# Turning x between the halves of v, b ahead of S3, and the weight copies a turn earlier

## The chip, the cores and the metric

One core of one Trainium2 chip runs the kernel. The metric is the time of one execution on the device in microseconds (us); lower is better.

## What is computed

Two sequences of 2048 rows with 256 columns pass through one layer: an attention-like block with running sums, then a mixture of 16 experts with four picked per token, and a shared expert.

```python
def _L0_attn_ref(x, w_qkv, w_swiglu, w_out):
    qkv = _rms(x) @ w_qkv.T
    q, k, v = jnp.split(qkv, 3, axis=-1)
    q, k = _rms(q), _rms(k)
    w = jnp.exp(k)
    kv_cum = jnp.cumsum(w * v, axis=1)
    w_cum = jnp.cumsum(w, axis=1)
    y = jax.nn.sigmoid(q) * (kv_cum / (w_cum + 1e-06))
    u, g = jnp.split(y @ w_swiglu.T, 2, axis=-1)
    return x + u * jax.nn.silu(g) @ w_out.T
...
x = x + _L0_attn_ref(_layernorm(x, axis=-1), ...)
x = x + _L0_ffn_ref(_layernorm(x, axis=-1), ...)
```

`_L0_ffn_ref` takes softmax and top-4 of `x @ gate_w.T`, adds the four experts' `silu(g) * u @ down` by their shares, and adds a shared expert of 704 hidden columns, scaled by a sigmoid.

## The kernel before

All products are made of three 32-bit ones: an operand is split in a high part (hi, rounded) and a low part (lo, the rest), and `three` (line 507) adds hi*hi, hi*lo and lo*hi in one bank of PSUM.

**Turns.** The 4096 tokens go in eight chunks of 512. One turn of the dense part works on three chunks at once: the *front* of chunk c (attention's hidden tiles S0 to S7, the output product W), the *shared* expert of chunk c - 1 (G5, G0 to G4, the down products D0 and D1, the routing) and *next*, the first part of chunk c + 1 (its norm, "b", k, q, v). `steps` (line 393) runs the turns pre, first, six steady ones in a loop, tail and last. After them come the routed experts (from line 707 on TensorE), which the change leaves as they are.

**Queues.** Each engine's program is written out in order in its `turn_`, and semaphores by `Signal` tie them. TensorE's order in a steady turn (lines 607 to 659) is: x, that is, the transposes of the normed rows xn2 of the chunk before (`turn_columns`, line 557); G5 with the router, G0 to G4; D0, D1; S0 to S3; b, the transposes of the next chunk's normed rows; k and q; S4 to S7; stat (square sums over partitions); W0 (tiles of 128 tokens 0 and 1), W1 (tiles 2 and 3); v. `FRONT_A = 4` (line 139) says how many S come ahead of b. Products of 512 columns are twelve per S, G, k, q or v; W0 and W1 have 48 of 256 columns each.

**The ring.** TensorE writes into three pairs of PSUM banks in turn (`FILLS`, line 140, is the order). `bank_pair` (line 514) waits until the pair's last content, three events back, has been read.

**VectorE around the turn's end** (lines 1339 to 1367): scale k and q; result 0 (`result`, line 1249: add W0 to the residual res, statistics of the rows x1, variance plus epsilon); two of the four scans that sum exp(k) along the tokens (`scans`, line 1230); `rows_normed(0)` (xn2 of tiles 0 and 1, line 1266); the other scans; result 1; `rows_normed(1)`. At the start of the following turn it splits x into feat_hi and feat_lo (`split_lo`, line 989). Between a result and its normed rows POOL raises the variance to the power -0.5 (line 1489). POOL also issues 16 scatters of routed rows per turn (`scatter`, line 1518): one each behind S5 and S6, four ahead of the first power, three between the powers, seven behind them.

**VectorE around b**: in the loop of line 1312 it multiplies S0 to S3 by their gates (`product`, line 1033) and does a piece of the routing behind each: rank behind S0, `route_slots` behind S2, `route_odds` behind S3. Then it splits b (feat_lo, line 1000), behind ScalarE's feat_hi (line 792), and `route_shares` follows. In the first turn it lowers three pieces of the weights (`lower_weights`, line 1139) behind S0, S1 and S2.

**SP** issues the loads and stores. In the first turn: xin for the next chunk (line 440), the store of x1 (line 469, behind the statistics of result 1), then `weight_rows` (line 423), the copies of the experts' weights into rows within memory, and padding rows. In each steady turn the load of xin comes first.

Of the kernel before, what the change touches and what calls it, by code (L numbers as in the profile page):

```python
# [138 lines left out]
FRONT_A = 4  # L139
FILLS = ["x", *SHARED_UP, "D0", "D1", *FRONT_UP[:FRONT_A], "b", "k", "q", *FRONT_UP[FRONT_A:], "stat", "W0", "W1", "v"]  # L140
# [4 lines left out]
def build(nc, x, w1, w_up, w_down, out, xn2_rows, acc, ids, picked):  # L145
# [4 lines left out]
    with ctx:  # L150
# [120 lines left out]
        pair_full = Signal(sem("pair_full"), [*FRONT_UP, "W0", "W1"], ["x", *SHARED_UP, "D0", "D1"],  # L271
# [3 lines left out]
        pair_done = Signal(sem("pair_done"), [*FRONT_UP, "W0", "W1"], ["x", *SHARED_UP], ["b"],  # L275
                           order=[e for e in FILLS if e not in ("stat", "D0", "D1", "k", "q", "v")])
        norm1 = Signal(sem("norm1"), (), (), ["stats", "aggr", "ve", "u0", "u1", "ue", "scale", "b"])
        norm2 = Signal(sem("norm2"), [f"{e}{w}" for w in range(2) for e in ("stats", "aggr", "ve", "xn2_")])
# [6 lines left out]
        x_top = Signal(sem("x_top"), (), ["hi0", "lo0", "hi1"])  # L285
# [119 lines left out]
        def _(sp):  # L405
# [29 lines left out]
            def turn_(turn):  # L435
# [35 lines left out]
                if turn.kind == "first":  # L471
                    sp.dma_start(sum_a[TOKENS:TOKENS + P, :], padrow[:, 0:D]).then_inc(zero_out, 16)
                    weight_rows()
                    sp.dma_start(listed[E * SPAN:LISTED, :].rearrange("(e p) d -> p e d", p=P),
                                 padrow[:, :].unsqueeze(1).to_broadcast([P, E, XW])).then_inc(pad_out, 16)
# [30 lines left out]
        def _(pe):  # L506
# [30 lines left out]
            def down(turn, events, w0, hidden, late):  # L537
# [3 lines left out]
                for fs in (range(n - late), range(n - late, n)):  # L541
                    for event, first in events:
                        if fs[0] == 0:
                            pair[event] = bank_pair(turn, event)
                        for h, t in enumerate((first, first + 1)):
                            for i in fs:
                                f = int(hidden[i][1:])
                                if t == 0:

                                    pe.wait_ge(*hid_low.at(turn, hidden[i]))  # L550
                                mm = three(ring[:, pair[event], h, 0:D],
                                           (hid_hi[:, f, t * P:(t + 1) * P], hid_lo[:, f, t * P:(t + 1) * P]),
                                           (whi_c(w0 + f * D, D), wlo_c(w0 + f * D, D)), i == 0, i == n - 1)
# [3 lines left out]
            def turn_columns(turn, event, rows, ready):  # L557
                s = bank_pair(turn, event)
                for w in range(2):
                    pe.wait_ge(*ready[w])  # L560
                    for k in range(KD):
                        for t in range(2 * w, 2 * w + 2):
                            mm = pe.transpose(ring[:, s, k, t * P:(t + 1) * P], rows[:, t, k * P:(k + 1) * P], ident[:, :])
# [5 lines left out]
            def turn_(turn):  # L569
                def shared_up(*which):  # L570
                    for i in which:
                        f = int(SHARED_UP[i][1:])
                        proj(turn, SHARED_UP[i], (SG0 + SIP + f * P, SG0 + f * P), 2 * SIP, feat_hi, feat_lo)

                def shared_up_with_router():

                    f, s = ST - 1, bank_pair(turn, SHARED_UP[0])
                    for k in range(KD):
                        pe.wait_ge(*(pair_done.at(turn, "x") if k else x_top.at(turn, "lo0")))
                        for h, c in enumerate((SG0 + SIP + f * P, SG0 + f * P)):  # L580
                            mm = three(ring[:, s, h, :], (whi_c(c + k * 2 * SIP, P), wlo_c(c + k * 2 * SIP, P)),
                                       (feat_hi[:, k, :], feat_lo[:, k, :]), k == 0, k == KD - 1)
# [24 lines left out]
                if turn.shared:  # L607
                    turn_columns(turn, "x", xn2, [norm2.before(turn, f"xn2_{w}") for w in range(2)])
                if turn.shared:
# [16 lines left out]
                    down(turn, (("D0", 0), ("D1", 2)), SD0, SHARED_UP, late=2)  # L626
# [8 lines left out]
                if turn.next:  # L635

                    turn_columns(turn, "b", bnorm, [norm1.at(turn, "b")] * 2)
# [5 lines left out]
                if turn.front:  # L643
                    front_up(*range(FRONT_A, FT))
# [110 lines left out]
        def _(act):  # L755
# [41 lines left out]
            def turn_(turn):  # L797
# [77 lines left out]
                if turn.next:  # L875
                    turned(turn, "b")

# [24 lines left out]
                if turn.front:  # L902
                    hidden(turn, FRONT_UP[FRONT_A:], between, log_table)
# [72 lines left out]
        def _(dve):  # L976
# [12 lines left out]
            def split_lo(turn, event):  # L989
                if event == "x":  # L990

                    dve.wait_ge(*pair_full.at(turn, "x"))
                    for k in range(KD):
                        V.tensor_copy(feat_hi[:, k, :], ring[:, slot_of(turn, "x"), k, :]).then_inc(*x_top.did(turn, f"hi{k}"))
                        dve.wait_ge(*x_top.at(turn, f"hi{k}"))
                        V.tensor_tensor(feat_lo[:, k, :], ring[:, slot_of(turn, "x"), k, :], feat_hi[:, k, :].bitcast(F32),
# [207 lines left out]
            ROUTING = [(route_rank,), (), (route_slots,), (route_odds,)]  # L1204

            def turn_(turn):
# [10 lines left out]
                if turn.shared:  # L1217
                    split_lo(turn, "x")
# [29 lines left out]

                def result(w):

                    dve.wait_ge(*pair_full.at(turn, f"W{w}"))
                    V.tensor_tensor(x1[:, 2 * w:2 * w + 2, :], res[:, 2 * w:2 * w + 2, :],
                                    ring[:, slot_of(turn, f"W{w}"), :, 0:D], ALU.add).then_inc(*pair_done.did(turn, f"W{w}"))
                    dve.wait_ge(*pair_done.at(turn, f"W{w}"))
                    for t in range(2 * w, 2 * w + 2):
# [3 lines left out]
                    for t in range(2 * w, 2 * w + 2):  # L1259
# [3 lines left out]
                    V.tensor_scalar(sc2[:, 0, 2 * w:2 * w + 2], mv2[:, 2 * w:2 * w + 2, 1], LN_EPS, None, ALU.add  # L1263
                                    ).then_inc(*norm2.did(turn, f"ve{w}"))

                def rows_normed(w):
                    dve.wait_ge(*pows.at(turn, ("n2a", "n2b")[w]))
                    for t in range(2 * w, 2 * w + 2):
# [42 lines left out]
                if turn.front:  # L1311
                    for f in range(FRONT_A):
# [6 lines left out]
                        if turn.kind == "first" and f + 3 < len(PIECES):  # L1319
                            lower_weights([f + 3])  # L1320
# [7 lines left out]
                if turn.front and turn.shared:  # L1328
                    route_shares(turn)
                if turn.next:  # L1330
# [261 lines left out]
```

## Time and profile before

| what | us |
|---|---|
| median of 3 runs (1122.78 to 1123.37) | 1122.97 |
| the profiled execution, its own time | 1129.45 |
| its span, first to last instruction | 1127.7 |
| TensorE (PE) busy | 912.7 (81%) |
| VectorE (DVE) busy | 712.8 (63%) |
| POOL busy | 559.4 (50%) |
| ScalarE (ACT) busy | 511.9 (45%) |

Busy time counts the instructions of an engine, without its waits. The terms of a sum are taken from the profiled execution and so are set against 1129.45; the median of the runs is 6.5 us lower. A timeline row has the start, the length, the engine and line, what is written and read, and in brackets how long the engine stood idle before it and who ended that. Matmuls overlap, so the step from one start to the next tells their cost, not the length shown.

### The profile page before, as it was taken

Reading aid. Unit: us, or ns where it says so; the run is one execution under the profiler, and the core shown is the slowest. Engines: PE = TensorE matmul, PEld = TensorE weight load, DVE = VectorE, ACT = ScalarE, POOL = GpSimd, SP = SyncE. Lnnn points to the kernel's source line nnn. Section 1 sums busy time; section 2 is a strip of 40 time slices with the busy share of each in tenths; the row PEclk is TensorE's granted clock in tenths of the full one; section 3 lists DMA queues with packets and bytes.
Section 4 is the critical chain, followed back from the end, with each engine's and each line's share of the span. In section 5 each row is a group of like instructions: output and inputs, shape, how many; then the busy total and the mean of one; then the engine's idle time right before and its main releaser. Section 6 shows DMA issues by size and latency. Waiting matters only on the chain.

```text
span 1127.7 us, 20769 instructions
## 1 busy us (share of the span) xinstructions
PE 912.7 (81%) x5376; PEld 812.0 (72%) x5377; DVE 712.8 (63%) x1802; ACT 511.9 (45%) x1087; POOL 559.4 (50%) x463
## 2 busy tenths in 40 slices
PE   3279948898898899889889897727999999999930
PEld 2168836786787787778778786516999989999930
DVE  4755734684783883783883863775776767767723
ACT  3545414444445345345345331544655556656520
POOL 2042212733733743643634637382776767777740
PEclk9689968998999999898999998867999999999975
DMA  6000950210210210210210204394877777777759
GB/s 246 19 1 14 315 170 1 103 37 5 97 37 10 92 37 16 87 37 16 87 37 21 82 19 174 136 334 104 131 133 128 130 129 125 133 125 130 120 126 363
DMA packets 78480, 115.78 MB, mean 103 GB/s; under 512 B 8784, under 2 KB 66256, under 8 KB 78064
## 3 DMA queue, kind: packets, MB, share of 16 engines
q1 hardware_dynamic: 50368, 73.28, 20.2%
q0 software_dynamic: 26928, 37.90, 18.9%
q10 hardware_dynamic: 1152, 4.19, 0.9%
q8 instruction: 17, 0.28, 0.1%
q14 instruction: 15, 0.12, 0.0%
HBM read 59.51 MB, written 65.27 MB: 111 GB/s over the span
## 4 chain that ended last, share of the span: by engine, by line
PE 33%; issue 32%; POOL 23%; DMA 6%; DVE 2%; ACT 2%; SPq 1%; POOLq 0%; DVEq 0%; ACTq 0%
PE ring L511 20%; POOL listed L1521 11%; POOL hid_lo L1463 10%; PE scr L511 5%; PE ring L671 2%; DMA part<-sum_b 2%; PE ring L688 1%; PE scr L703 1%; PE scr L704 1%; DMA sum_a<-ysb,put_now 1%; PE ring L689 1%; DMA listed<-xrow,slot_u 1%; POOL sc L1489 1%; SPq L500 1%; DMA wraw<-w 1%
## 5 line engine op out<-in xcount | busy, mean ns | idle before, releaser
L1463 POOL TENSOR_TENSOR hid_lo<-hid,hid_hi 128x512 fp32r<-128x512 f32 x112 | 151.3, 1351 | 280.5 <-ACT hid_hi L773 280.0
L511 PE MATMUL ring<-feat_hi,whi 128*128 128x512 f32 x288 | 130.2, 452 | 57.0 <-DVE feat_lo L1000 37.2
L1521 POOL DMA_INDIRECT listed<-xrow,slot_u x128 | 143.6, 1122 | 37.1 <-issue 36.8
L1533 POOL DMA_INDIRECT sum_a<-ysb,put_now x72 | 112.3, 1560 | 78.3 <-ACT ysb L941 49.1
L1047 DVE TENSOR_TENSOR hid<-gate,ring 128x512 f32<-128x512 f32 x112 | 76.0, 679 | 97.9 <-ACT gate L780 94.9
L780 ACT ACTIVATE gate<-ring 128x512 f32<-128x512 f32 x112 | 67.2, 600 | 144.8 <-PE ring L511 144.6
L511 PE MATMUL ring<-whi,hid_hi 128*128 128x256 f32 x448 | 126.9, 283 | 1.7 <-POOL hid_lo L1463 1.7
L511 PE MATMUL ring<-whi,hid_lo 128*128 128x256 f32 x448 | 126.7, 283 | 0.0
L511 PE MATMUL ring<-wlo,hid_hi 128*128 128x256 f32 x448 | 126.7, 283 | 0.0
L1533 POOL DMA_INDIRECT sum_b<-ysb,put_now x72 | 112.1, 1556 | 27.5 <-DMA sum_b<-ysb,put_now 16.0
L511 PE MATMUL ring<-feat_lo,whi 128*128 128x512 f32 x288 | 124.8, 433 | 0.0
L511 PE MATMUL ring<-feat_hi,wlo 128*128 128x512 f32 x288 | 124.0, 431 | 0.0
L511 PE MATMUL ring<-y_hi,whi 128*128 128x512 f32 x256 | 102.4, 400 | 19.1 <-issue 19.1
L511 PEld LDWEIGHTS ring<-feat_hi,whi 128*128 128x128 f32 x288 | 62.4, 217 | 75.4 <-DVE feat_lo L1000 36.3
L511 PE MATMUL ring<-ew_hi,xt_hi 128*128 x288 | 100.5, 349 | 8.5 <-issue 8.5
L511 PE MATMUL ring<-y_lo,whi 128*128 128x512 f32 x256 | 101.4, 396 | 0.0
L511 PE MATMUL ring<-y_hi,wlo 128*128 128x512 f32 x256 | 101.1, 395 | 0.0
L511 PE MATMUL ring<-ew_hi,xt_lo 128*128 x288 | 94.1, 327 | 0.0
L511 PE MATMUL ring<-ew_lo,xt_hi 128*128 x288 | 93.9, 326 | 0.0
L511 PEld LDWEIGHTS ring<-whi,hid_hi 128*128 128x128 f32 x448 | 85.9, 192 | 2.7 <-POOL hid_lo L1463 2.1
L773 ACT CAST hid_hi<-hid 128x512 fp32r<-128x512 f32 x112 | 68.6, 613 | 40.2 <-DVE hid L1047 40.2
L511 PEld LDWEIGHTS ring<-wlo,hid_hi 128*128 128x128 f32 x448 | 85.9, 192 | 0.7
(207 smaller groups left out, 2272.0 us busy)
## 6 DMA issues: line engine op xcount, KB each, us to landing
xg<-listed SPq DMA_DIRECT2D x144, 144.0 KB
eraw<-w_rows SPq DMA_DIRECT2D x16, 608.0 KB, 9.8
w_rows<-w_up SPq DMA_DIRECT2D x1, 5632.0 KB, 22.4
xin<-x SPq DMA_DIRECT2D x8, 512.0 KB, 3.5
sum_b<-x SPq DMA_DIRECT2D x8, 512.0 KB, 3.2
sum_a<-xn SPq DMA_DIRECT2D x8, 512.0 KB, 2.9
part<-sum_a SPq DMA_DIRECT2D x8, 512.0 KB, 12.6
part<-sum_b SPq DMA_DIRECT2D x8, 512.0 KB, 14.1
```

The lines of the kernel that those rows point to most:

```text
L500: sp.dma_start(part[:, n, i, :], s[0:TOKENS, :].rearrange("(p i n) d -> i p (n d)", p=P, i=JOIN)[i]).then_inc(part_in[i], 16)
L511: mm = pe.matmul(out, lhs[a], rhs[b], start=first and n == 0, stop=last and n == 2)
L671: mm = pe.transpose(ring[:, 0, b, k * P:(k + 1) * P], xg[:, at, k * P:(k + 1) * P], ident[:, :])
L688: pe.transpose(ring[:, 2, b, 0:P], eh[:, b, 0:P], ident[:, :])
L689: mm = pe.transpose(ring[0:TWICE, 2, b, P:2 * P], eh[:, b, P:P + TWICE], ident[:, :])
L703: pe.matmul(scr[:, b, 0:D], ht_hi[0:TWICE, b, P:2 * P], ew_hi[0:TWICE, to], start=False, stop=False)
L773: nc.scalar.copy(hid_hi[:, f, :], hid[:, every.index(event) % 2, :]).then_inc(*hid_top.did(turn, event))
L780: nc.scalar.activation(gate[:, i % 2, :], ring[:, slot_of(turn, event), 1, :], ACT.Silu).then_inc(*silu.did(turn, event))
L1047: V.tensor_tensor(hid[:, i % 2, :], gate[:, i % 2, :], ring[:, slot_of(turn, event), 0, :], ALU.mult).then_inc(*pair_done.did(turn, event))
L1463: G.tensor_tensor(hid_lo[:, f, :], hid[:, silu.events[turn.kind].index(event) % 2, :], hid_hi[:, f, :].bitcast(F32), ALU.subtract).then_in ...
L1521: G.indirect_dma_start(out=listed, out_offset=bass.IndirectOffsetOnAxis(ap=slot_u[:, i:i + 1], axis=0), in_=xrow[:, i % TT, :], in_offset= ...
L1533: G.indirect_dma_start(out=sums[j % SUMS], out_offset=bass.IndirectOffsetOnAxis(ap=put_now[:, at:at + 1], axis=0), in_=ysb[:, j, :], in_of ...
```

## The change

Five things move, and the arithmetic stays.

- **TensorE, end of the turn.** W0 and W1 write their two tiles side by side into one bank (`apart_by=D`). v is made in two halves (`values`), and x of this turn's chunk is turned between them, no longer at the start of the next turn.
- **VectorE, end of the turn.** All scans come first, then both results, both halves of the normed rows, and the split of x, now into y_hi and y_lo; the shared products read those.
- **b.** `FRONT_A` is 3 and `FRONT_B` 4: b is turned behind S2, and S3 comes between b and k. VectorE splits b ahead of the odds and of S3's product; in the first turn the three pieces of weights are lowered behind b.
- **POOL.** Seven scatters come ahead of the first power, none between the powers.
- **SP, first turn.** The copies of the weights and the padding rows are issued right behind the load of xin, ahead of the store of x1.

```diff
-FRONT_A = 4
-FILLS = ["x", *SHARED_UP, "D0", "D1", *FRONT_UP[:FRONT_A], "b", "k", "q", *FRONT_UP[FRONT_A:], "stat", "W0", "W1", "v"]
+FRONT_A, FRONT_B = 3, 4
+FILLS = [*SHARED_UP, "D0", "D1", *FRONT_UP[:FRONT_A], "b", *FRONT_UP[FRONT_A:FRONT_B], "k", "q", *FRONT_UP[FRONT_B:],
+         "stat", "W0", "W1", "x", "v"]
+PARTS = [range(0, 2), range(2, TT)]
...
+                if turn.kind == "first":
+                    sp.dma_start(sum_a[TOKENS:TOKENS + P, :], padrow[:, 0:D]).then_inc(zero_out, 16)
+                    weight_rows()
+                    sp.dma_start(listed[E * SPAN:LISTED, :].rearrange("(e p) d -> p e d", p=P),
+                                 padrow[:, :].unsqueeze(1).to_broadcast([P, E, XW])).then_inc(pad_out, 16)
+
                 def store_acc():
...
-                if turn.kind == "first":
-                    sp.dma_start(sum_a[TOKENS:TOKENS + P, :], padrow[:, 0:D]).then_inc(zero_out, 16)
-                    weight_rows()
...
-                        for h, t in enumerate((first, first + 1)):
+                        for t in tiles:
+                            h, at = divmod((t - tiles[0]) * apart_by, CHUNK)
...
-                                mm = three(ring[:, pair[event], h, 0:D],
+                                mm = three(ring[:, pair[event], h, at:at + D],
...
-                    down(turn, (("W0", 0),), WO0, FRONT_UP, late=1)
-                    down(turn, (("W1", 2),), WO0, FRONT_UP, late=1)
+                    for w, tiles in enumerate(PARTS):
+                        down(turn, ((f"W{w}", tiles),), WO0, FRONT_UP, late=1, apart_by=D)
+
+                def values(h, s):
+
+                    for k in range(KD):
+                        at = QKV0 + 2 * D + h * P + k * 3 * D
+                        mm = three(ring[:, s, h, :], (whi_c(at, P), wlo_c(at, P)), (feat_hi[:, k, :], feat_lo[:, k, :]),
+                                   k == 0, k == KD - 1)
+                    return mm
                 if turn.next:
-                    proj(turn, "v", (QKV0 + 2 * D, QKV0 + 2 * D + P), 3 * D, feat_hi, feat_lo)
+                    v_pair = bank_pair(turn, "v")
+                    values(0, v_pair)
+                if turn.front:
+                    turn_columns(turn, "x", xn2, [norm2.at(turn, f"xn2_{w}") for w in range(len(PARTS))])
+                if turn.next:
+                    values(1, v_pair).then_inc(*pair_full.did(turn, "v"))
...
-            ROUTING = [(route_rank,), (), (route_slots,), (route_odds,)]
+            ROUTING = [(route_rank,), (), (route_slots,)]
...
-                if turn.shared:
-                    split_lo(turn, "x")
...
                 if turn.next:
                     split_lo(turn, "b")
                 if turn.front and turn.shared:
+                    route_odds(turn)
+                if turn.front:
+                    for f in range(FRONT_A, FRONT_B):
+                        product(turn, f"S{f}")
+                if turn.front and turn.shared:
                     route_shares(turn)
...
-                if turn.next:
-                    scans(wsum, ksb, wend, "wsum", early_rows)
-                else:
-                    early_rows()
+                    scans(wsum, ksb, wend, "wsum", lambda: None)
                 if turn.front:
-                    result(1)
-                    rows_normed(1)
+
+                    if turn.kind != "first":
+                        dve.wait_ge(x1_out, (turn.t + 1) * 16 if turn.kind == "steady" else (CHUNKS - 1) * 16)
+                    dve.wait_ge(*res_done.at(turn, "res"))
+                    for w in range(len(PARTS)):
+                        result(w)
...
+                    for w in range(len(PARTS)):
+                        rows_normed(w)
+                    split_lo(turn, "x")
...
-                        scatter(2, 6)
+                        scatter(2, 9)
```

VectorE in the steady turn, from the slots of the routing (slot_f, slot_u) to the split of b (feat_lo); hid is a product with its gate, rt and total belong to the odds and shares. Register work is left out. Before:

```order
L1115 TENSOR_REDUCE slot_f<-rt 128x16
L1119 CAST slot_u<-slot_f 128x16
L1047 TENSOR_TENSOR hid<-gate,ring 128x512
L1124 SCALAR_TENSOR_TENSOR rt<-odds,rt 128x64
L1126 TENSOR_SCALAR rt<-odds 128x64
L1127 RECIPROCAL rt<-rt 128x64
L1128 TENSOR_TENSOR rt<-rt 128x64
L1000 TENSOR_TENSOR feat_lo<-ring,feat_hi 128x1024
L1132 TENSOR_REDUCE total<-rt 128x4
```

and in the change:

```order
L1137 TENSOR_REDUCE slot_f<-rt 128x16
L1141 CAST slot_u<-slot_f 128x16
L1022 TENSOR_TENSOR feat_lo<-ring,feat_hi 128x1024
L1146 SCALAR_TENSOR_TENSOR rt<-odds,rt 128x64
L1148 TENSOR_SCALAR rt<-odds 128x64
L1149 RECIPROCAL rt<-rt 128x64
L1150 TENSOR_TENSOR rt<-rt 128x64
L1069 TENSOR_TENSOR hid<-gate,ring 128x512
L1154 TENSOR_REDUCE total<-rt 128x4
```

The split of b now stands ahead of the odds and of the product of S3.

VectorE at the turn's end: qsb is the scaled q, wsum the scans, x the sum of residual and W (`result`), xn the normed rows. Before:

```order
L1341 TENSOR_TENSOR qsb<-qsb,bnorm 128x1024
L1252 TENSOR_TENSOR x<-res,ring 128x512
L1256 BN_STATS st<-x 128x6 x2
L1260 BN_AGGR mv<-st 128x2 x2
L1263 TENSOR_SCALAR sc<-mv 128x2
L1233 SCALAR_TENSOR_TENSOR wsum<-ones_row,wend,ksb 128x256 x2
L1269 TENSOR_SCALAR xn<-x,mv,sc 128x256 x2
L1233 SCALAR_TENSOR_TENSOR wsum<-ones_row,wend,ksb 128x256 x2
L1239 COPY wend<-wsum 128x4
L1252 TENSOR_TENSOR x<-res,ring 128x512
```

and in the change:

```order
L1373 TENSOR_TENSOR qsb<-qsb,bnorm 128x1024
L1253 SCALAR_TENSOR_TENSOR wsum<-ones_row,wend,ksb 128x256 x4
L1259 COPY wend<-wsum 128x4
L1276 TENSOR_TENSOR x<-res,ring 128x512
L1281 BN_STATS st<-x 128x6 x2
L1285 BN_AGGR mv<-st 128x2 x2
L1288 TENSOR_SCALAR sc<-mv 128x2
L1276 TENSOR_TENSOR x<-res,ring 128x512
```

All four scans stand ahead of the first result; the second follows at once, and both normed halves behind it.

TensorE at the turn's end: the last products of v (from feat_hi and feat_lo), the loop's branch, the transposes of xn and the first shared product. Before:

```order
L511 MATMUL ring<-feat_hi,whi 128x512
L511 MATMUL ring<-feat_lo,whi 128x512
L511 MATMUL ring<-feat_hi,wlo 128x512
L396 COMPARE_AND_BRANCH
L563 MATMUL ring<-ident,xn 128x128 x8
```

and in the change:

```order
L514 MATMUL ring<-feat_hi,wlo 128x512
L568 MATMUL ring<-ident,xn 128x128 x4
L568 MATMUL ring<-ident,xn 128x128 x4
L514 MATMUL ring<-feat_hi,whi 128x512
L514 MATMUL ring<-feat_lo,whi 128x512
L514 MATMUL ring<-feat_hi,wlo 128x512
L398 COMPARE_AND_BRANCH
L514 MATMUL ring<-y_hi,whi 128x512
```

The transposes now stand in this turn, with six products of v behind them, and the first shared product reads y_hi.

## Rows read from the trace of the kernel before

**Rows 1.** Waits of TensorE over the whole run: us in total, times, longest us.

```profile
engine line waited for: us in total, times, longest us
PE ring L511 <- DVE feat_lo L1000: 37.2, 8, 7.1
...
PE scr L592 <- DVE selb L1087: 16.0, 2, 15.5
```

**Rows 2.** Timeline of TensorE, first shared product of the first two steady turns.

```profile
start us, us, engine line op out<-in xcount [idle before <-releaser]
115.05 0.79 PE L511 MATMUL ring<-feat_hi,whi 128*128 128x512 f32 x1 [1.51 <-DVE feat_lo L996]
...
216.38 0.50 PE L511 MATMUL ring<-feat_hi,whi 128*128 128x512 f32 x1 [1.51 <-DVE feat_lo L996]
```

**Rows 3.** Timeline of TensorE, end of the third steady turn.

```profile
373.55 0.40 PE L511 MATMUL ring<-feat_hi,whi 128*128 128x512 f32 x1
...
376.31 0.60 PE L563 MATMUL ring<-ident,xn 128*128 128x128 f32 x4
379.15 0.66 PE L563 MATMUL ring<-ident,xn 128*128 128x128 f32 x4 [2.25 <-DVE xn L1269]
381.32 0.79 PE L511 MATMUL ring<-feat_hi,whi 128*128 128x512 f32 x1 [1.51 <-DVE feat_lo L996]
```

**Rows 4.** Timeline of VectorE, the same turn's end.

```profile
371.93 1.39 DVE L1233 TENSOR_TENSOR_SCAN wsum<-ones_row,wend,ksb 128x256 f32<-128x256 f32 x2
...
375.41 0.69 DVE L1252 TENSOR_TENSOR x<-res,ring 128x512 f32<-128x512 f32 x1
...
378.28 0.82 DVE L1269 TENSOR_SCALAR xn<-x,mv,sc 128x256 f32<-128x256 f32 x2 [0.84 <-POOL sc L1489]
```

**Rows 5.** Timeline of POOL, the same turn's end.

```profile
366.48 0.99 POOL L1521 DMA_INDIRECT listed<-xrow,slot_u  x1 [0.16 <-issue]
...
372.23 0.97 POOL L1489 TENSOR_TENSOR sc<-sc,power 128x2 f32<-128x2 f32 x1
...
377.52 0.72 POOL L1489 TENSOR_TENSOR sc<-sc,power 128x2 f32<-128x2 f32 x1 [0.21 <-DVE sc L1263]
```

**Rows 6.** Timeline of TensorE, from b to S4 in the fourth steady turn.

```profile
419.50 1.04 PE L563 MATMUL ring<-ident,bnorm 128*128 128x128 f32 x8
425.16 0.79 PE L511 MATMUL ring<-feat_hi,whi 128*128 128x512 f32 x1 [4.63 <-DVE feat_lo L1000]
...
432.31 0.39 PE L511 MATMUL ring<-y_hi,whi 128*128 128x512 f32 x1
```

**Rows 7.** Timeline of VectorE and ScalarE, the same place.

```profile
417.61 0.69 DVE L1047 TENSOR_TENSOR hid<-gate,ring 128x512 f32<-128x512 f32 x1 [2.15 <-ACT gate L780]
...
421.00 0.69 DVE L1047 TENSOR_TENSOR hid<-gate,ring 128x512 f32<-128x512 f32 x1
...
422.25 1.01 ACT L792 CAST feat_hi<-ring 128x1024 fp32r<-128x1024 f32 x1
...
423.81 1.22 DVE L1000 TENSOR_TENSOR feat_lo<-ring,feat_hi 128x1024 fp32r<-128x1024 f32 x1
```

**Rows 8.** Busy time and granted clock (PEclk) behind the ends of three waits of TensorE.

```profile
core 0: us, PE busy (x) PEld busy (x) DVE busy (x) ACT busy (x) POOL busy (x), PEclk, DMA share, GB/s
381.00:384.00 3.00, 2.68 (x6) 2.15 (x7) 2.96 (x5) 0.00 (x0) 2.39 (x3) 0.50 0.41 147
425.20:428.40 3.20, 3.20 (x8) 2.53 (x9) 0.65 (x4) 0.00 (x0) 0.00 (x0) 0.50 0.00 0
712.00:715.40 3.40, 3.00 (x12) 2.17 (x12) 3.24 (x9) 3.33 (x5) 1.30 (x1) 1.00 0.00 0
```

**Rows 9.** Timeline of TensorE, a wait in the last turn.

```profile
712.40 0.50 PE L511 MATMUL ring<-feat_hi,whi 128*128 128x512 f32 x1 [1.85 <-DVE hid L1047]
```

**Rows 10.** Timeline of SP and VectorE, the copies and the load behind them.

```profile
44.15 0.38 SPq L440 DMA_DIRECT2D xin<-x  x1
...
111.72 0.97 SPq L426 DMA_DIRECT2D w_rows<-w_up  x1
...
157.20 1.41 DVE L1008 BATCH_NORM_STATS2 st<-xin 128x6 f32<-128x256 f32 x4 [17.93 <-DMA xin<-x]
```

**Rows 11.** Timeline of TensorE and ScalarE, b in the first turn.

```profile
68.40 1.50 ACT L760 CAST whi<-wraw 128x1536 fp32r<-128x1536 f32 x1
...
77.14 0.79 PE L511 MATMUL ring<-feat_hi,whi 128*128 128x512 f32 x1 [7.12 <-DVE feat_lo L1000]
```

More of the change, by code:

```diff
@@ L572, in shared_up @@
                         f = int(SHARED_UP[i][1:])
-                        proj(turn, SHARED_UP[i], (SG0 + SIP + f * P, SG0 + f * P), 2 * SIP, feat_hi, feat_lo)
+                        proj(turn, SHARED_UP[i], (SG0 + SIP + f * P, SG0 + f * P), 2 * SIP, y_hi, y_lo)
                 def shared_up_with_router():
@@ L578, in shared_up_with_router @@
                     for k in range(KD):
-                        pe.wait_ge(*(pair_done.at(turn, "x") if k else x_top.at(turn, "lo0")))
+                        pe.wait_ge(*(pair_done.before(turn, "x") if k else x_top.before(turn, "lo0")))
                         for h, c in enumerate((SG0 + SIP + f * P, SG0 + f * P)):
                             mm = three(ring[:, s, h, :], (whi_c(c + k * 2 * SIP, P), wlo_c(c + k * 2 * SIP, P)),
-                                       (feat_hi[:, k, :], feat_lo[:, k, :]), k == 0, k == KD - 1)
+                                       (y_hi[:, k, :], y_lo[:, k, :]), k == 0, k == KD - 1)
                     mm.then_inc(*pair_full.did(turn, SHARED_UP[0]))
@@ L625, in turn_ @@
                         shared_up(5)
-                    down(turn, (("D0", 0), ("D1", 2)), SD0, SHARED_UP, late=2)
+                    down(turn, (("D0", range(0, 2)), ("D1", range(2, TT))), SD0, SHARED_UP, late=2, apart_by=CHUNK)
                 if turn.front:
@@ L643, in turn_ @@
                 if turn.front:
-                    front_up(*range(FRONT_A, FT))
+                    front_up(*range(FRONT_B, FT))
                 if turn.next:
@@ L876, in turn_ @@
                     turned(turn, "b")
+                if turn.front:
+                    hidden(turn, FRONT_UP[FRONT_A:FRONT_B], between)
+                if turn.next:
                     def take(part, to):
@@ L902, in turn_ @@
                 if turn.front:
-                    hidden(turn, FRONT_UP[FRONT_A:], between, log_table)
+                    hidden(turn, FRONT_UP[FRONT_B:], between, log_table)
                 else:
@@ L1335, in turn_ @@
                 if turn.front:
-                    for f in range(FRONT_A, FT):
+                    for f in range(FRONT_B, FT):
                         product(turn, f"S{f}")
+                        if turn.kind == "first" and f < FRONT_B + 2:
+                            lower_weights([f])
                 if turn.next:
@@ L1485, in turn_ @@
                     if turn.shared:
-                        scatter(2, 6)
+                        scatter(2, 9)
                     for w, event in enumerate(("n2a", "n2b")):
                         pool.wait_ge(*norm2.at(turn, f"ve{w}"))
-                        G.tensor_tensor(sc2[:, 1, 2 * w:2 * w + 2], sc2[:, 0, 2 * w:2 * w + 2], power[:, 2 * w:2 * w + 2], ALU.pow
-                                        ).then_inc(*pows.did(turn, event))
-                        if turn.shared and not w:
-                            scatter(6, 9)
+                        t0, t1 = PARTS[w][0], PARTS[w][-1] + 1
+                        G.tensor_tensor(sc2[:, 1, t0:t1], sc2[:, 0, t0:t1], power[:, t0:t1], ALU.pow).then_inc(*pows.did(turn, event))
                     if turn.next:
```

68 lines of the change are left out of this document (33 added, 35 removed).

## The prediction, made before the changed kernel had run

> **What bounds the kernel now.** Eight chunks first pass through the dense part, one per turn; the routed experts behind it are not touched by this change. In the dense part TensorE has most of the work, so I listed first what TensorE waits for. Two entries matter [rows 1]: 37.2 us in eight waits for feat_lo of line 1000 (the split of the next chunk's turned rows "b"), and 16.0 us for selb, of which one wait alone is 15.5.
>
> Then I took the length of a turn from the start of its first shared product [rows 2, 3]: the first steady turn lasts 216.38 - 115.05 = 101.3 us, the two after it (381.32 - 216.38) / 2 = 82.5 each. So one turn is 18.9 us too long, and it is the one with the wait of 15.5.
>
> Its cause is in the transfers. SP issues the copies of the expert weights at 111.72, behind the first turn, and the first steady turn's load of xin is queued behind them on SP: VectorE waits 17.93 us for it, until 157.20 [rows 10]. selb comes later in VectorE's order, and TensorE needs selb.
>
> In an ordinary turn TensorE stands twice. Behind the turning of b it waits 4.63 us, and the 24 products of k and q then need 432.31 - 425.16 = 7.15 us [rows 6] because the granted clock is 0.50, the 1.2 GHz level [rows 8]. At full speed 12 such products take 376.31 - 373.55 = 2.76 us [rows 3], so 24 take 5.52: the fall of the clock costs 1.63. At the turn's end it waits 2.25 us for the normed rows xn and 1.51 for the split of x [rows 3], and the clock falls again [rows 8].
>
> **The change part by part.**
>
> *Copies of the weights, moved on SP from behind the first turn's x1 store to the turn's start.* From 111.72 to the landing of the load behind them at 157.20 they take 45.5 us [rows 10]. Begun behind the first turn's own xin load, issued at 44.15, they end near 90. What SP has queued behind them now is the x1 store of the first turn, which it issued just before 111.72 and which waits for statistics of that time: it loses nothing. The xin load of the first steady turn then finds an empty queue, like those of the later turns. The turn becomes an ordinary one: **18.9 us** gained, with the clock's share in it. The least this could bring is 0 (the queue is late anyway), the most 18.9.
>
> *S3 put between the turning of b and k.* FRONT_A falls from 4 to 3. I follow one turn. VectorE multiplies S2 at 417.61, then computes the slots until 420.97, where S3's product now begins at 421.00 [rows 7]. Before, S3's product and the odds came next, and the split of b only at 423.81. Now the split comes right behind the slots. Is feat_hi ready? S2's product ends at 418.3. In the present order feat_hi starts 0.56 behind the end of S3's product (421.69 to 422.25, hid_hi lies between) and takes 1.01; so 418.3 + 0.56 + 1.01 = 419.9: yes. The split is done at 420.97 + 1.22, and k starts 0.13 later, as it does now (423.81 + 1.22 to 425.16): 422.32 in place of 425.16. S3 is done by then: b is turned one S earlier (12 products, 2.76 us), and S3 takes just that time, so TensorE still ends this piece at 420.5 (419.50 + 1.04) and idles 1.8 us, not 4.63. The gain is **2.84** per turn, six turns, **17.0 us**. What is late next: the odds (2.1 us, 421.69 to 423.81) and S3's product on VectorE, until 425.0. S4 reuses S3's pair behind k and q, at 427.8, and ScalarE's square of k waits for k, full at 425.1: no cost.
>
> The clock behind the shorter idle time: the nearest row is a wait of 1.85 us in the last turn [rows 9], and there the granted clock stayed at 1.00 for the products behind it [rows 8]. Behind the 4.63 us it fell to 0.50. 1.8 is near the first. I take no fall: 6 x 1.63 = **9.8 us**; the other end is 0.
>
> *A rule beside it.* The Trainium skill, page "TensorE: Matmul & The Clock Gate", section "What's actually happening", says the ramp's penalty is under 1% of a typical kernel's span and should not be fitted. Here it does not agree with the rows: 1.63 us behind 14 waits is 22.8 us, 2.0% of 1127.7. By the page the 14 would cost at most 11.3, b's six at most 4.8, and the sum would end near 1078.
>
> *The first turn's b.* There TensorE waits 7.12 us, to 77.14, and ScalarE's last weight piece runs 68.40 to 69.90 [rows 11]. VectorE's lowering of three pieces moves behind the split. Then the same 0.56, 1.01, 1.22 and 0.13 follow ScalarE: k at 72.8, 4.3 us earlier. **4.3 us**. I assume that the clock still falls here. The lowered pieces are needed at W0, behind k, q and four S. The bound below is the cover by S3, 2.76.
>
> *The end of the turn.* Results 0 and 1 now follow all scans, and x is turned between the halves of v. I follow the chain. A result takes 378.28 - 0.84 - 375.41 = 2.03 [rows 4]. VectorE is free for the scans where result 0 began, at 371.93 - 2.03 = 369.9; four scans are two pairs of 1.39, and the end copy some 0.1, so result 0 begins at 372.8 and result 1 ends at 376.9, against 377.44 now. But POOL now issues seven scatters before the first power. Four took 372.23 - 366.48 = 5.75, 1.44 each [rows 5]; seven end at 376.5, the powers of 0.97 and 0.72 at 377.5 and 378.2. The normed rows take 0.75 each, so both halves are ready near 379.1: exactly the present time (378.28 + 0.82). The split follows as now, and the next shared product starts at 381.32 as now. TensorE reads v's first half at 373.6, which needs W0's pair read by VectorE (372.8 + 0.69): no cost. It then idles about 2.8 us, turns x and fills the split's 1.5 us with v's second half. So the idle time is the same, placed otherwise, and I expect the clock to fall as now. **0**. Bounds: +0.5 per turn gained if the scatters are quicker (VectorE's 376.9 then decides), and 1.63 if the clock does not fall.
>
> Two tiles in one bank, the read of 512 columns in one piece and y_hi/y_lo as home of x: the products are as many, the read has 128x512 elements as before (0.69 [rows 4]), and y is written again only behind the last shared product, as ScalarE's order has it now. 0. The tail has neither k nor v; its POOL chain is the same length. 0.
>
> **The sum.** 18.9 + 17.0 + 9.8 + 4.3 = 50.0. The profiled execution took 1129.45 us (span 1127.7); the median of the runs is 1122.97, 6.5 lower. 1129.45 - 50.0 - 6.5 = **1073.0 us**. (0.2%, 2.2 us, is about what a measurement of this kernel can tell from no change.)
>
> **Rivals.**
> - *The clock falls behind b all the same.* For it: a fall may also come from idle time that is cut in pieces, as at the turn's end, and this order keeps one piece. Against it: the 1.85 us wait that it survived. Time: 1073.0 + 9.8 = 1082.8. By the page of the Trainium skill the price, 1078, lies between; it is within this case's chance.
> - *The clock stays up at the turn's end too*, as one idle time of 2.8 us takes the place of 2.25 and 1.51. Seven ends by 1.63: 1061.6. Against it: 2.8 in one piece is more than the 1.85 that was survived.
> - *POOL sets the end of the turn.* Nothing is left between the seven scatters and the powers, so each 0.1 us per scatter costs 0.7 per turn, and six turns have them. At 1.74 each (VectorE now runs its scans and statistics beside them) the turn loses 2.1, in all 12.6: 1085.6.
> - *Slower than before*, by the same queue, in its extreme: it must eat 50.0 + 2.2 us, 8.7 per turn, so a scatter has to take 1.44 + 8.7 / 7 = 2.7 us. Then 1125.2. Those shown take 1.44, so little speaks for it.
> - *The copies don't get out of the way*: xin is late as before, 1073.0 + 18.9 = 1091.9. Against it: SP's order, in which the load now stands 60 us behind them.
>
> **How the numbers follow.** Forecast 0.50; clock falls behind b 0.25; clock stays at the end 0.10; POOL stretched 0.07; copies 0.03; slower 0.03; no change to speak of 0.02. The range runs from a little below the second clock case (1061.6 less 0.5 x 7 = 1058) to the stretched POOL with part of the clock lost, 1090. That leaves out the copies, the slower cases and part of the mixed ones. Faster 0.95, same 0.02, slower 0.03.
>
> **What would show it.** In the profile of the changed kernel: no wait of 15 us for selb, and the first steady turn within 1 us of the next; TensorE's wait for feat_lo of b near 1.8 us in steady turns, with k and q in 5.5 us (7.1 if the clock fell); about 2.8 us idle before the turning of x and the next shared product some 7.8 us behind the start of v, as now (373.55 to 381.32). Steady turns of 78 us confirm the sum; 80 says the clock fell, 82 that the split of b is late for another reason. The forecast is wrong if the powers on POOL start over 1 us after the second result, or if a product in the first turn waits while the copies run.

## The result, and the profile after it

The changed kernel takes **1077.28 us** (median; 1076.24 to 1077.98) where the kernel before took 1123.17 beside it: a ratio of 0.9583, 95% interval 0.9559 to 0.9606. The forecast was 1073.0, from 1058 to 1090. The profiled execution took 1076.24 us, its span is 1074.5 and its mean granted clock 0.932; it lies 1.0 below the median, where that of before lay 6.5 above.

TensorE's waits over the whole run (us in total, times, longest us):

```profile
engine line waited for: us in total, times, longest us
...
PE ring L514 <- DVE feat_lo L1022: 20.9, 8, 2.7
PE ring L568 <- DVE xn L1294: 20.6, 11, 3.3
...
PE scr L597 <- DVE selb L1109: 0.5, 1, 0.5
```

The single wait of 15.5 us for selb [rows 1] is gone. The waits for feat_lo fell from 37.2 to 20.9, not by as much as forecast. TensorE's timeline, first shared product of the first two steady turns and of the turn behind the last steady one:

```profile
109.92 0.40 PE L514 MATMUL ring<-y_hi,whi 128*128 128x512 f32 x1
...
187.91 0.50 PE L514 MATMUL ring<-y_hi,whi 128*128 128x512 f32 x1
...
580.88 0.39 PE L514 MATMUL ring<-y_hi,whi 128*128 128x512 f32 x1
```

The first steady turn lasts 77.99 us in place of 101.3 [rows 2]; the five behind it (580.88 - 187.91) / 5 = 78.6 each. In the trace of before the same five end at this row, so they took (630.22 - 216.38) / 5 = 82.8 each, where the prediction read 82.5 from two:

```profile
630.22 0.77 PE L511 MATMUL ring<-feat_hi,whi 128*128 128x512 f32 x1 [1.60 <-DVE feat_lo L996]
```

Now b, in the third steady turn. TensorE from the turning of b to S4:

```profile
300.95 1.03 PE L568 MATMUL ring<-ident,bnorm 128*128 128x128 f32 x8
301.74 0.47 PE L514 MATMUL ring<-y_hi,whi 128*128 128x512 f32 x1
...
307.36 0.79 PE L514 MATMUL ring<-feat_hi,whi 128*128 128x512 f32 x1 [2.62 <-DVE feat_lo L1022]
...
314.41 0.39 PE L514 MATMUL ring<-y_hi,whi 128*128 128x512 f32 x1
```

S3 runs where TensorE was idle [rows 6], but k still waits 2.62 us, not 1.8, and k and q still need 314.41 - 307.36 = 7.05 us. The granted clock explains the slow k and q; it is shown behind b, at two turns' ends and, in the last line, behind one of these:

```profile
core 0: us, PE busy (x) PEld busy (x) DVE busy (x) ACT busy (x) POOL busy (x), PEclk, DMA share, GB/s
307.40:310.60 3.20, 3.20 (x8) 2.52 (x9) 2.32 (x9) 0.62 (x1) 0.65 (x1) 0.51 0.00 0
262.80:266.00 3.20, 2.84 (x11) 2.54 (x12) 1.86 (x5) 0.00 (x0) 2.42 (x6) 0.50 0.52 178
341.95:345.00 3.05, 2.76 (x15) 1.92 (x15) 2.27 (x5) 0.18 (x1) 2.27 (x5) 1.00 0.54 182
344.90:348.00 3.10, 3.09 (x14) 2.55 (x15) 3.07 (x4) 0.98 (x2) 2.49 (x3) 1.00 0.32 113
```

Behind b it is at 1.2 GHz, in each of the six turns; at the turn's end in every second one. And the shared products behind the turn's end, slow before [rows 8], run at 2.4 GHz (last line, and so in all six turns).

Why k still waits shows on VectorE and POOL, the same turn:

```profile
302.38 0.21 DVE L1128 TENSOR_TENSOR rt<-filled,scr 128x64 f32<-128x64 f32 x1
...
302.72 1.19 DVE L1134 TENSOR_TENSOR rt<-rt,nth 128x256 f32<-128x256 f32 x1
303.94 1.41 DVE L1136 TENSOR_TENSOR rt<-rt 128x256 f32<-128x256 f32 x1
305.38 0.42 DVE L1137 TENSOR_REDUCE slot_f<-rt 128x16 f32<-128x256 f32 x1
...
306.02 1.22 DVE L1022 TENSOR_TENSOR feat_lo<-ring,feat_hi 128x1024 fp32r<-128x1024 f32 x1
```

```profile
302.33 2.74 POOL L1489 TENSOR_TENSOR hid_lo<-hid,hid_hi 128x512 fp32r<-128x512 f32 x2 [1.67 <-ACT hid_hi L792]
```

Two products of the slots (the rows with 128x256 elements) take 1.19 and 1.41 us and end at 303.91 and 305.35, each at about the end of one of POOL's two subtractions (the pair ends at 305.07). The trace of before had a sign of it, at the place of [rows 7]: VectorE, then POOL.

```profile
418.55 1.20 DVE L1112 TENSOR_TENSOR rt<-rt,nth 128x256 f32<-128x256 f32 x1
419.78 0.42 DVE L1114 TENSOR_TENSOR rt<-rt 128x256 f32<-128x256 f32 x1
...
421.60 0.62 DVE L1124 SCALAR_TENSOR_TENSOR rt<-odds,rt 128x64 f32<-128x64 f32 x1
...
422.95 0.83 DVE L1128 TENSOR_TENSOR rt<-rt 128x64 f32<-128x64 f32 x1
```

```profile
418.16 1.31 POOL L1463 TENSOR_TENSOR hid_lo<-hid,hid_hi 128x512 fp32r<-128x512 f32 x1 [1.67 <-ACT hid_hi L773]
420.88 1.26 POOL L1463 TENSOR_TENSOR hid_lo<-hid,hid_hi 128x512 fp32r<-128x512 f32 x1 [1.41 <-ACT hid_hi L773]
422.42 1.27 POOL L1463 TENSOR_TENSOR hid_lo<-hid,hid_hi 128x512 fp32r<-128x512 f32 x1 [0.28 <-ACT hid_hi L773]
```

There one product was caught and the second, of the same size, took 0.42. Two instructions of the odds, which then stood ahead of the split of b, were caught as well: 0.62 and 0.83 us, where the changed kernel's take 0.21 and 0.22 behind the split. In the changed order S3's activation no longer lies between ScalarE's copies of S1 and S2, so POOL gets its second subtraction earlier, and the second product is caught as well.

### The profile page after: what moved, and what is told of

Same layout as the page of the kernel before. It is cut to its first block, busy times and chain, and to the rows that moved or that the text cites. A ratio compares the mean times of both kernels' runs of the same rounds, so it can differ in the third digit from the quotient of the medians.

```text
span 1074.5 us, 20764 instructions
## 1 busy us (share of the span) xinstructions
PE 901.4 (84%) x5376; PEld 801.6 (75%) x5377; DVE 711.8 (66%) x1802; ACT 512.3 (48%) x1087; POOL 557.2 (52%) x463
## 3 DMA queue, kind: packets, MB, share of 16 engines
q1 hardware_dynamic: 50368, 73.28, 20.9%
## 4 chain that ended last, share of the span: by engine, by line
PE 39%; issue 27%; POOL 21%; DMA 6%; DVE 3%; ACT 3%; SPq 1%; POOLq 0%; DVEq 0%; ACTq 0%
PE ring L514 25%; POOL listed L1545 10%; POOL hid_lo L1489 9%; PE scr L514 5%; PE ring L690 3%; DMA part<-sum_b 2%; PE ring L707 2%; PE scr L722 1%; PE scr L723 1%; DMA sum_a<-ysb,put_now 1%; PE ring L708 1%; DMA listed<-xrow,slot_u 1%; POOL sc L1516 1%; DMA wraw<-w 1%; SPq L503 1%
## 5 line engine op out<-in xcount | busy, mean ns | idle before, releaser
L514 PE MATMUL ring<-y_hi,whi 128*128 128x512 f32 x448 | 180.6, 403 | 28.8 <-issue 19.9
L514 PE MATMUL ring<-y_lo,whi 128*128 128x512 f32 x448 | 177.4, 396 | 0.0
L514 PE MATMUL ring<-y_hi,wlo 128*128 128x512 f32 x448 | 177.2, 396 | 0.0
L1557 POOL DMA_INDIRECT sum_a<-ysb,put_now x72 | 112.2, 1559 | 77.9 <-ACT ysb L963 50.6
L1069 DVE TENSOR_TENSOR hid<-gate,ring 128x512 f32<-128x512 f32 x112 | 76.1, 680 | 86.9 <-ACT gate L799 82.5
L514 PEld LDWEIGHTS ring<-y_hi,whi 128*128 128x128 f32 x448 | 85.8, 192 | 49.4 <-issue 22.5
L514 PEld LDWEIGHTS ring<-y_hi,wlo 128*128 128x128 f32 x448 | 85.8, 192 | 18.4
L514 PEld LDWEIGHTS ring<-y_lo,whi 128*128 128x128 f32 x448 | 86.0, 192 | 16.7
L976 ACT ACTIVATE eg<-ring 128x176 f32<-128x176 f32 x144 | 45.7, 317 | 87.7 <-PE ring L514 87.7
## 6 DMA issues: line engine op xcount, KB each, us to landing
part<-sum_a SPq DMA_DIRECT2D x8, 512.0 KB, 12.1
part<-sum_b SPq DMA_DIRECT2D x8, 512.0 KB, 13.8
```

The lines of the kernel that those rows point to most:

```text
L514: mm = pe.matmul(out, lhs[a], rhs[b], start=first and n == 0, stop=last and n == 2)
L976: nc.scalar.activation(eg[:, b, :], ring[:, 1, b, 0:EI], ACT.Silu).then_inc(silu_done[j], 1)
L1069: V.tensor_tensor(hid[:, i % 2, :], gate[:, i % 2, :], ring[:, slot_of(turn, event), 0, :], ALU.mult).then_inc(*pair_done.did(turn, event))
L1557: G.indirect_dma_start(out=sums[j % SUMS], out_offset=bass.IndirectOffsetOnAxis(ap=put_now[:, at:at + 1], axis=0), in_=ysb[:, j, :], in_of ...
```

## Experiments: the parts of the change, undone or alone

All were timed beside the kernel before. "Alone" gains are (1 - ratio) x 1123.2.

**The copies back** (one block moved on SP):

```
-                if turn.kind == "first":
...
-                    weight_rows()
...
                                  x1[:, :, :]).then_inc(x1_out, 16)
+                if turn.kind == "first":
...
+                    weight_rows()
```

> The changed kernel with the copies of the weights issued behind the store of the sums again, as before. If the copies on SP's queue were what held the first steady turn (18.9 us of wait for the selection in the profile of before), that turn alone goes from 78.0 back to about 97 to 101 us and the kernel takes 1077.3 + 19 = about 1096 us. If the wait went because the turn's other work was reordered, nothing changes: 1077 us. If the new order covers part of it, something between, near 1086 us.

1091.08 us, ratio 0.9691 (0.9665 to 0.9716): 12.1 us lost against the changed kernel's 0.9583. The wait for selb is back (13.8 us in one piece). Right in place, smaller in the median than both the 18.9 and the 19 expected. Its four executions lie from 1089.5 to 1095.2, and the profiled one is the longest: 19.0 above the changed kernel's.

**The copies alone**: the kernel before, with that block taken from behind the x1 store to the turn's start.

> The kernel before with only the copies moved ahead. If their cost stands by itself: 1123.2 - 18.9 = about 1104 us, with the wait for the selection (15.5 us in one piece) gone from TensorE's waits and every other turn as before. If they were hidden anyway: 1123 us. If issuing them early delays the first turn's own loads: 1108 to 1112 us, with the first shared product later than 115.05 us.

1109.81 us, 0.9866 (0.9841 to 0.9890): 15.1 gained, 12.4 to 17.9. The wait is 0.5 us; the first shared product starts at 114.54, so the first turn was not hurt.

**b back behind S3** in the changed kernel:

```
-FRONT_A, FRONT_B = 3, 4
+FRONT_A, FRONT_B = 4, 4
...
```

Only TensorE's order, and S3 with it, goes back: VectorE still splits b ahead of the odds.

> The changed kernel with b behind S3 again, so that nothing lies between b and k; only this is undone. By the prediction's terms (2.84 + 1.63 us in each of six turns, 4.3 in the first) it should take 1077.3 + 31 = about 1108 us. By the trace of the changed kernel, where k still waits 2.62 us and the clock falls behind b as it did, the cover is worth only 1.93 us a turn: 1077.3 + 12, with the first turn's up to 4 on top, 1089 to 1093 us. If VectorE's slots set the time whichever way b stands: 1077 to 1080 us.

1099.78 us, 0.9768 (0.9744 to 0.9792): 20.8 lost, more than the 12 to 16 that I read from the trace of the changed kernel, less than the prediction's 31. In the third steady turn k waits 4.10 us, and k and q need 8.26.

**b alone** in the kernel before, with the orders on ScalarE and VectorE that follow from it:

```
-FRONT_A = 4
+FRONT_A, FRONT_B = 3, 4
...
-            ROUTING = [(route_rank,), (), (route_slots,), (route_odds,)]
+            ROUTING = [(route_rank,), (), (route_slots,)]
...
```

> The kernel before with only b's part of the change: b ahead of S3, the odds behind the split. By the prediction's terms 1123.2 - 31 = 1092 us. If the parts add up as medians, 1123.2 - (45.9 - 15 - 10) = about 1102 us. If the clock's falls couple the parts (a fall behind b that a shorter wait at the turn's end removes or brings), less than 1.93 us a turn is left: 1110 us or more.

1100.61 us, 0.9771 (0.9743 to 0.9800): 25.7 gained, 22.5 to 28.9. k waits 2.62 us here as well, but in four of six steady turns the clock stays up behind it. TensorE and the clock in one of them:

```profile
329.58 0.49 PE L512 MATMUL ring<-feat_hi,whi 128*128 128x512 f32 x1 [2.62 <-DVE feat_lo L1007]
...
335.17 0.39 PE L512 MATMUL ring<-y_hi,whi 128*128 128x512 f32 x1
```

```profile
329.60:332.80 3.20, 3.20 (x14) 2.65 (x15) 2.34 (x9) 0.78 (x2) 0.62 (x1) 1.00 0.00 0
```

k and q take 5.59 us, and these turns are 78.5 us long: as long as the changed kernel's 78.6, which has the turn's end changed too.

**The turn's end alone** (copies and b both back by the edits above, the rest as changed). It is not quite alone: VectorE's order at b stays as changed, with the split of b ahead of the odds and, in the first turn, of the lowered weights.

> The changed kernel with both the copies and b put back: against the kernel before only the turn's end differs (products in two and two tiles side by side, x turned inside v, the results behind the scans). By the prediction it is worth nothing: 1123 us. By the distance from the start of v to its end in the two traces (14.76 us against 13.38 and 12.71) it is worth 1.4 to 2.05 us in each of six turns: 1123.2 - 10 = about 1113 us. If the gain that the trace shows at v is given back by a later start of the attention: 1121 to 1124 us.

1114.64 us, 0.9913 (0.9883 to 0.9943): 9.8 gained, 6.4 to 13.1, not nothing. Some of it belongs to VectorE's order at b: k waits 4.09 us in place of 4.63 [rows 6], and in the first turn 3.96 in place of 7.12 [rows 11]. How much is not shown. Its five steady turns behind the first take (619.30 - 209.73) / 5 = 81.9:

```profile
209.73 0.39 PE L513 MATMUL ring<-y_hi,whi 128*128 128x512 f32 x1
...
333.50 0.79 PE L513 MATMUL ring<-feat_hi,whi 128*128 128x512 f32 x1 [4.09 <-DVE feat_lo L1021]
...
341.81 0.39 PE L513 MATMUL ring<-y_hi,whi 128*128 128x512 f32 x1
...
619.30 0.39 PE L513 MATMUL ring<-y_hi,whi 128*128 128x512 f32 x1
```

k and q, 341.81 - 333.50 = 8.31 us, are slower than before (7.15 in [rows 6]): part of the gain, the clock takes back behind b.

**The kernel before, profiled again** (no edit).

> The kernel before, unchanged, profiled a second time. The first profiled execution lay 6.5 us above the median and waited 15.5 us for the selection in the first steady turn. If the length of that wait is what differs from one execution to the next, an execution near the median waits about 9 to 12 us there and agrees everywhere else; if the difference is spread over the program, the wait is 15 us again and other stretches are shorter.

The profiled execution took 1124.17 us, span 1122.4 against 1127.7.

```profile
PE scr L592 <- DVE selb L1087: 13.5, 2, 13.1
```

The longest wait is 13.1 in place of 15.5, which is 2.4 of the 5.3 us; 2.9 lie at the other end of the run (from the last turn's first shared product to the end 426.5 in place of 429.4). So neither expectation held: the wait varies, and so does another part.

## Experiments: what k waits for, and the turn's end

**The slots behind b** on VectorE:

```
-            ROUTING = [(route_rank,), (), (route_slots,)]
+            ROUTING = [(route_rank,)]
...
-                if turn.front and turn.shared:
-                    route_odds(turn)
                 if turn.front:
                     for f in range(FRONT_A, FRONT_B):
                         product(turn, f"S{f}")
                 if turn.front and turn.shared:
+                    route_slots(turn)
+                    route_odds(turn)
                     route_shares(turn)
```

> The changed kernel with VectorE's slots, odds and shares put behind b's split and S3's product, so that ScalarE's copy of b (done 1.0 us behind its start) is what the split waits for. If the slots beside GpSimd's subtractions (two of them at 1.19 and 1.41 us) are what k waits for, the wait falls from 2.62 to about 0.7 us, the clock no longer falls behind b, and k and q take 5.6 instead of 7.25 us: 3.5 us in each of six turns, 1077.3 - 21 = about 1056 us. If the clock falls all the same: 1.9 us a turn, 1066 us. If the lateness only moves to S3's product or the sums of squares behind it: 1077 us.

1055.28 us, 0.9394 (0.9360 to 0.9429). VectorE, then TensorE:

```profile
297.70 1.22 DVE L1022 TENSOR_TENSOR feat_lo<-ring,feat_hi 128x1024 fp32r<-128x1024 f32 x1 [1.60 <-ACT feat_hi L811]
...
299.96 0.42 DVE L1134 TENSOR_TENSOR rt<-rt,nth 128x256 f32<-128x256 f32 x1
300.42 0.42 DVE L1136 TENSOR_TENSOR rt<-rt 128x256 f32<-128x256 f32 x1
```

```profile
299.06 0.49 PE L514 MATMUL ring<-feat_hi,whi 128*128 128x512 f32 x1 [0.70 <-DVE feat_lo L1022]
```

The split waits for ScalarE's copy, k for 0.70 us, and the clock stays up behind b in all six turns. This shows that the slots held k, not whether their place or POOL made them long.

**POOL kept off the slots**, VectorE's order as changed:

```
                     for f in range(FT):
+                        if f == 1 and turn.next and turn.shared:
+                            pool.wait_ge(*pair_done.at(turn, "b"))
                         lower(f"S{f}")
```

> The changed kernel, VectorE's order untouched; GpSimd's subtractions for S1 and S2 wait until b's split is done, so that nothing of GpSimd runs beside the slots. If the subtractions hold the two slot instructions (1.19 and 1.41 us beside them, 0.42 each alone in the last experiment), the split starts 1.5 to 1.9 us sooner, k waits about 1 us, and with the clock staying up 3.1 us go in each of six turns: about 1058 us; with the clock falling all the same 1066 to 1068 us. If the slots' place in VectorE's order is what costs and GpSimd has no part in it: 1077 us.

1055.22 us, 0.9386 (0.9365 to 0.9407). VectorE, POOL and TensorE:

```profile
294.76 0.42 DVE L1134 TENSOR_TENSOR rt<-rt,nth 128x256 f32<-128x256 f32 x1
295.22 0.42 DVE L1136 TENSOR_TENSOR rt<-rt 128x256 f32<-128x256 f32 x1
...
296.31 1.22 DVE L1022 TENSOR_TENSOR feat_lo<-ring,feat_hi 128x1024 fp32r<-128x1024 f32 x1
```

```profile
297.69 2.57 POOL L1489 TENSOR_TENSOR hid_lo<-hid,hid_hi 128x512 fp32r<-128x512 f32 x2 [4.97 <-DVE feat_lo L1022]
```

```profile
297.66 0.49 PE L514 MATMUL ring<-feat_hi,whi 128*128 128x512 f32 x1 [0.87 <-DVE feat_lo L1022]
```

With the same slots in the same place but POOL later, both products take 0.42 us, k waits 0.87 and the clock stays up. It is POOL's subtractions that hold them. The Trainium skill, page "SBUF — State Buffer", section "Who interferes with whom", says that a VectorE instruction with two inputs in SBUF contends with a GpSimd instruction that reads SBUF, that the ports the two share are locked exclusively and the order of issue decides who is blocked, and that a VectorE instruction with at most one SBUF input is spared outside the modes that use both ports. The traces agree: the two products, both of whose inputs are in SBUF, go from 0.42 to 1.19 and 1.41 when POOL has started first, while the split, with one input in ring (PSUM), took 1.22 in the experiment before, begun beside POOL's subtractions (295.97 to 298.52), as it does here without them.

**x behind the whole of v**:

```
-         "stat", "W0", "W1", "x", "v"]
+         "stat", "W0", "W1", "v", "x"]
...
                     values(0, v_pair)
+                    values(1, v_pair).then_inc(*pair_full.did(turn, "v"))
                 if turn.front:
                     turn_columns(turn, "x", xn2, [norm2.at(turn, f"xn2_{w}") for w in range(len(PARTS))])
-                if turn.next:
-                    values(1, v_pair).then_inc(*pair_full.did(turn, "v"))
```

> The changed kernel with x turned behind the whole of v instead of between its halves. If VectorE's chain to the normed rows sets when x is turned, the wait ahead of x shrinks by v's half (1.4 us) and the same time is waited behind x for its split: 1077 us, within 2 us. If the place of the wait decides the clock, falls move: none at the turn's end would give 1.6 us in every second turn, 1072 us; one in every turn would cost as much, 1082 us.

1079.62 us, 0.9597 (0.9562 to 0.9633): not to be told from the changed kernel. x waits 1.30 us, then the first shared product 1.51 for the split; the clock now falls at the turn's end in five of six steady turns and stays up behind b in four. The falls move; the time stays.

**The second scan behind the rows**: result 0 ahead of the scans, result 1 and the rows between them; on POOL:

```
-                        scatter(2, 9)
+                        scatter(2, 7)
...
+                        if turn.shared and not w:
+                            scatter(7, 9)
```

> The changed kernel with the first half's result ahead of the scans and the second scan behind the normed rows; on GpSimd two of the scatters go between the two powers. If VectorE's chain scans, results, rows is what x waits for, the rows come 1.2 us sooner in each of six turns and the wait of 2.40 us falls to 1.2: 1077.3 - 7 = about 1070 us, 1066 if the clock then stays up at the turn's end. If GpSimd's scatters, done 0.2 us ahead of need, hold the powers: 1077 us. If the later scan delays the attention: 1080 us or more.

1079.25 us, 0.9606 (0.9571 to 0.9641): no gain. VectorE in the third steady turn:

```profile
338.50 0.17 DVE L1288 TENSOR_SCALAR sc<-mv 128x2 f32<-128x2 f32 x1
338.69 0.75 DVE L1294 TENSOR_SCALAR xn<-x,mv,sc 128x256 f32<-128x256 f32 x2
340.50 0.73 DVE L1294 TENSOR_SCALAR xn<-x,mv,sc 128x256 f32<-128x256 f32 x2 [1.06 <-POOL sc L1520]
```

VectorE now stands 1.06 us for the second power, which comes behind the two scatters: the wait moved to POOL.

**Three tiles and one** in the output product:

```
-PARTS = [range(0, 2), range(2, TT)]
+PARTS = [range(0, 3), range(3, TT)]
```

> The changed kernel with the output product in three tiles and one instead of two and two. VectorE's sums, statistics and rows come to the same length, so if the whole chain on VectorE sets when x is turned: 1077 us, within 2 us. If only what lies behind the last product counts, one tile instead of two behind it saves about 0.9 us a turn: 1071 us. If the first power (for three tiles, 0.9 us later on VectorE) and GpSimd's scatters now hold the rows: 1079 to 1083 us.

1074.38 us, 0.9555 (0.9534 to 0.9577); the intervals overlap with the changed kernel's, so a gain of 3 us is not shown.

**Slots behind b, and rows earlier** (the second scan now behind x's split; of POOL's scatters five ahead of the powers and the other nine behind both, so two are moved there and not seven):

```
+                        for w in range(len(PARTS)):
+                            rows_normed(w)
+                        split_lo(turn, "x")
...
+                    result(0)
                 if turn.next:
-                    scans(wsum, ksb, wend, "wsum", lambda: None)
+                    scans(wsum, ksb, wend, "wsum", results)
...
-                        scatter(2, 9)
+                        scatter(2, 7)
```

> The version with the slots behind b (1055.3 us), with the first half's result ahead of the scans, the second scan behind x's split, and seven of GpSimd's scatters moved behind both powers instead of two between them. If the scatters between the powers were what kept the earlier rows from paying, x is turned about 1.5 us sooner in each of six turns: 1055.3 - 9 = about 1046 us. If VectorE's statistics and powers in a row leave the same wait as before: 1055 us. If the scan or the scatters come too late for the next turn: 1058 us or more.

1053.70 us, 0.9365 (0.9346 to 0.9385), the lowest median, but not to be told from the 1055.28 of the slots behind b: the 9 us expected of the rows did not come, and the five steady turns behind the first are 74.4 us in place of 75.1.

## Why the prediction was right, and where it was not

The total came out 4.3 us above the forecast, with errors of both signs inside; that it lies so near is in part luck. From one profiled execution to the other the time fell 1129.45 - 1076.24 = 53.2 us, 3.2 more than the 50.0 added up; but the changed kernel's profile lay 1.0 below its median, not 6.5 above, which put the forecast 7.5 too low. Luck is in the turns as well: 78.6 us looks like the 78 that was to confirm the sum, yet the clock fell behind b in each of them, and the turn's end, put at 0, made up for it.

- **Copies, 18.9.** The mechanism was as told. The term was too large: 15.1 alone, 12.1 undone. It was read from one execution, whose wait was 15.5 us; four others with the copies late waited 13.1 to 14.0.
- **S3's cover, 2.84 a turn.** It was 2.01 (4.63 to 2.62). The step that failed is "the split is done at 420.97 + 1.22", which left the slots as long as they were in [rows 7]. They became about 1 us longer, because the change moved POOL's second subtraction beside them. Where POOL was kept away, the wait was 0.87: the cover is then worth 3.76.
- **No fall of the clock behind b, 1.63 a turn.** This step missed in the changed kernel (six falls), and the rival of 0.25 is what happened there. With b alone it held in four turns of six, at the same wait of 2.62 us.
- **First turn, 4.3.** k came 3.95 earlier (77.14 to 73.19) and, against the assumption, at full clock; the first shared product came 5.13 earlier.
- **The turn's end, 0.** Undersized: 9.8 in the run that keeps VectorE's order at b as well. From the start of v to the next shared product it is 7.8 us, as forecast, where the clock fell, and 7.05 in every second steady turn, where it stayed up. Behind it the shared products run at 2.4 GHz in all six, where the term kept the slow clock. POOL's seven scatters took 9.50 us (330.64 to 340.14 in the third steady turn), 1.36 each and not 1.44, so the second power waited for VectorE's second result. On top of b it adds nothing to a settled steady turn (78.6 against 78.5): there its gain is paid back by the falls behind b.
- **The 6.5 us of the profiled execution**, taken off whole, also hold part of the long selb wait that the 18.9 counted.

The parts alone give 15.1 + 25.7 + 9.8 = 50.6 us, together 46.8; VectorE's order at b is in both of the last two terms. What decides in which wait the clock falls stays open: 2.62 us brought it down six times of six in one kernel and twice of six in another, whose turns differ at their end. Behind b, waits of 0.9 us and less never did.

A fall behind b costs 7.05 - 5.59 = 1.5 us (k and q of the changed kernel and of b alone), the six 9 us, 0.8% of the changed kernel. That is four times what a measurement tells from no change, so they belong in the sum. The Trainium skill, page "TensorE: Matmul & The Clock Gate", section "What's actually happening", puts the ramp's penalty at under 1% of a typical kernel's span; these six stay below that.

## What to carry to other kernels

When work is moved, look at what then runs beside each instruction of the chain, on VectorE and POOL above all: an instruction whose length in the trace comes in two values is a warning. Take a stall's length from several executions before counting it, and don't count its surplus again as the execution's offset. Sums over parts hold only roughly where the clock can fall in either of two waits, or where two of the experiments keep the same piece of the change.

## What the hardware showed unexpectedly

Two VectorE products of 128x256 took 0.42 us alone and up to 1.41 beside POOL's subtractions; removing that overlap gave 22 us (1077.28 to 1055.22): 1.75 us of wait and 1.5 of clock in each of six turns make 19.5 of them, and the rest is not traced. And a fall saved at one place came back at another: with x behind v the falls went from b to the turn's end and the time stayed within the interval.
